# Attention score operands: two transfers of 72 partitions per quarter in place of eight, from repeated and overlapping sources, and stores issued one quarter ahead

## The chip, the core and the metric

The kernel runs on one core of one Trainium2 chip. The metric is the device time of one execution in microseconds (us), lower is better. The profile shows the engines TensorE (PE, with its weight loads as PEld), VectorE (DVE), ScalarE (ACT), GpSimd (POOL) and the queue of SyncE (SPq), which issues all the DMA transfers that matter here. The core has 16 DMA engines; a transfer is cut into parts that run on some or all of them.

## The reference, cut to what matters

Two decoder layers on x of shape (16, 128, 128): in each a self-attention stage, a stage on a context tensor and a feed-forward stage. The change touches only layer 1, whose first two stages are softmax attentions with 16 heads of 8 dimensions:

```
# L1_attn: 16 heads of 8, a causal window of 32
q, k, v = proj(hidden, Wq), proj(hidden, Wk), proj(hidden, Wv)
scores = einsum('bhqd,bhkd->bhqk', q, k) / sqrt(8) + bias
out = einsum('bhqk,bhkd->bhqd', softmax(scores), v)

# L1_xattn: keys and values from the context, a temperature for each head
qk = einsum('bhqd,bhkd->bhqk', Q, K)
...   # mean, max and variance of the scores go through a small MLP to t
out = einsum('bhqk,bhkd->bhqd', softmax(qk / (2 * t)), V)
```

## The kernel before, in words

The 2048 tokens (16 batches of 128) are worked in NC = 4 quarters of CT = 512 columns, that is 4 batches each. Layer 1 runs as blocks, one after the other: `attention_front` "a", `attention` "b" (masked), `attention_front` "c" (context), `temperatures`, `attention` "d", `ffn1`. A block ends when all its engines have ended their part.

`attention_front` computes q and k with the feature on the partition (128 partitions, 512 columns a quarter) and splits each number into PARTS = 3 bf16 pieces (high, middle, low), so that a bf16 product of the pieces keeps the precision: L1296 writes the high piece, L1321 the middle, L1324 the low one. The six pieces of quarter `c` lie in `K.q9[:, c, 0:6, :]`.

For the scores of one head, TensorE contracts over ROWS * PARTS = 72 partitions: nine blocks of 8 dimensions, every piece of q against every piece of k. So the pieces have to be laid out with (piece, dimension) on the partition and (head, token) along the row. SyncE does this through DRAM. `store_chunk` (L1331) writes the six pieces of a quarter to `part_dram`, 128 KB each. `spread_chunk` (L1338) waits for these stores (L1340) and loads two tiles back, `q9` and `k9`, each 72 partitions with rows of 8192 bf16 numbers (16 KB). The 24 rows (3 pieces x 8 dimensions) of q stand three times in `q9`, in groups of 24 partitions; in `k9` the three groups hold the pieces turned by 0, 1 and 2, so that all nine pairs meet. The table `RUNS` (L1176) lists the runs: three transfers of 24 rows for q, and 24, 16, 8, 8 and 16 rows for k. That is 8 loads with 144 rows, 2.36 MB, and 6 stores with 0.79 MB per quarter.

Quarter 0 is stored and loaded by the front's SyncE block (L1243 to L1247). Quarters 1 to 3 are done by the block that uses them (L1382 in `attention`, L1620 in `temperatures`), strictly in the order store(c), wait, load(c). The tiles of attention "d" are those that `temperatures` has used, so nothing is loaded for it. TensorE waits for the loads of a quarter before its first scores (`arrived`, L1454, L1651, L1652). In attention "b" a batch has two units of 8 heads: TensorE writes the mask (L1393) and the scores (L1399), VectorE takes the maximum (L1545) and subtracts it (L1548), ScalarE takes the exponential (L1475). In `temperatures` TensorE writes scores at L1639, VectorE takes the maximum at L1723.

Nothing plans or reorders the work: each engine runs what is written, in that order. All the DMAs are issued by SyncE, and what one issue puts on a DMA engine is worked there behind what was issued before.

Of the kernel before, what the change touches and what calls it, by code (L numbers as in the profile page):

```python
# [13 lines left out]
BF = mybir.dt.bfloat16  # L14
# [8 lines left out]
H = 16  # L23
HD = D // H
T = B * S
NC = 4
CT = T // NC
# [1021 lines left out]
def ffn0(nc, K, A, sem):  # L1049
# [9 lines left out]
    with ExitStack() as tmp:  # L1059
# [14 lines left out]
        with nc.Block() as block:  # L1074
# [50 lines left out]
            def _(dve):  # L1125
# [34 lines left out]
                for c in range(NC):  # L1160
                    ch = slice(c * CT, (c + 1) * CT)
                    V.tensor_scalar(big[:, :, ch], big[:, :, ch], sc[:, 3:4], MAGIC, ALU.mult, ALU.add).then_inc(s["hr"], 1)
                    if c % 2:
# [7 lines left out]
PARTS = 3  # L1171
ROWS = PARTS * HD

RUNS = ([(ROWS * g, 0, PARTS) for g in range(PARTS)],  # L1176
        [(0, 0, PARTS)] + [run for g in range(1, PARTS)
                           for run in ((ROWS * g, g, PARTS - g), (ROWS * g + HD * (PARTS - g), 0, g))])


def pipelined(eng, step, lag):


    for b in range(B + lag):
        step(b)


def pipelined_by_chunk(eng, step, lag, arrived):

    for c in range(NC):  # L1190
        arrived(c)
        for b in range(c * BC, (c + 1) * BC):
            step(b)
    for b in range(B, B + lag):
        step(b)
# [19 lines left out]
def attention_front(nc, K, A, sem, name, from_ctx, weights, biases):  # L1215
# [7 lines left out]
    with ExitStack() as tmp:  # L1223
# [14 lines left out]
        with nc.Block() as block:  # L1238
            @block.sync
            def _(sp):  # L1240
                if from_ctx:
                    sp.dma_start(ctok[:, :, :], A["ctx_1024"].rearrange("b t c -> t b c")).then_inc(s["ctx_loaded"], 16)
                for c in range(NC):  # L1243
                    sp.wait_ge(s["lo"], 2 * (c + 1))
                    if c == 0:
                        store_chunk(K, sp, 0)
                        spread_chunk(K, sp, 0)  # L1247
# [77 lines left out]
                                        op=ALU.subtract).then_inc(s["lo"], 1)  # L1325


CHUNK_SPREAD = 16 * sum(len(runs) for runs in RUNS)


def store_chunk(K, sp, c):  # L1331

    for i in range(2):
        for j in range(PARTS):
            sp.dma_start(K.part_dram[i][c, j].rearrange("d h t -> h d t"), K.q9[:, c, PARTS * i + j, :]).then_inc(K.stored[c], 16)


def spread_chunk(K, sp, c):  # L1338

    sp.wait_ge(K.stored[c], 16 * 2 * PARTS)  # L1340
    for i, t in enumerate((K.q9, K.k9)):
        for row, first, n in RUNS[i]:
            sp.dma_start(t[row:row + HD * n, c, :, :].rearrange("p h t -> p (h t)"),
                         K.part_dram[i][c, first:first + n].rearrange("j d h t -> (j d) (h t)")).then_inc(K.spread[c], 16)


def attention(nc, K, A, sem, name, spreading, banded, tempered, wo, bias):
# [8 lines left out]
    with ExitStack() as tmp:  # L1356
        def sb(nm, shape, dt=FP):
            return tmp.enter_context(nc.sbuf_tensor(name + nm, shape, dt))
        d = [sb(f"d{u}", [P, UH, S]) for u in range(2)]
# [18 lines left out]
        with nc.Block() as block:  # L1378
            if spreading:
                @block.sync  # L1380
                def _(sp):
                    for c in range(1, NC):  # L1382
                        store_chunk(K, sp, c)
                        spread_chunk(K, sp, c)

            @block.tensor
            def _(pe):
# [65 lines left out]
                if spreading:  # L1453
                    pipelined_by_chunk(pe, step, 3, lambda c: pe.wait_ge(K.spread[c], CHUNK_SPREAD))  # L1454
                else:
# [121 lines left out]
def temperatures(nc, K, A, sem):  # L1577
# [8 lines left out]
    with ExitStack() as tmp:  # L1586
        def sb(nm, shape, dt=FP):
            return tmp.enter_context(nc.sbuf_tensor("t_" + nm, shape, dt))
# [10 lines left out]
        t = sb("t_row", [1, 2, NH])  # L1599
# [7 lines left out]
        def by_unit(eng, step, lag, arrived=None):  # L1607

            for n in range(UNITS + lag):
                if arrived and n % (2 * BC) == 0 and 0 < n < UNITS:  # L1610
                    arrived(n // (2 * BC))
                step(n, n % 4)
# [4 lines left out]
        with nc.Block() as block:  # L1617
            @block.sync
            def _(sp):
                for c in range(1, NC):  # L1620
                    store_chunk(K, sp, c)
                    spread_chunk(K, sp, c)

            @block.tensor
            def _(pe):
                pe.wait_ge(s["minus"], 1)

                def step(n, m):
# [13 lines left out]
                    if unit(n - 1):  # L1642
# [7 lines left out]
                        last.then_inc(s["shifted"], 1)  # L1650
                pe.wait_ge(K.spread[0], CHUNK_SPREAD)  # L1651
                by_unit(pe, step, 1, lambda c: pe.wait_ge(K.spread[c], CHUNK_SPREAD))  # L1652

# [266 lines left out]
def program(nc, A, out):  # L1920
    with ExitStack() as ctx:
        def sb(name, shape, dt=FP):
            return ctx.enter_context(nc.sbuf_tensor(name, shape, dt))

        signals = []

        def sem(name):
            signals.append(nc.alloc_semaphore(name=name))
            return signals[-1]

        K = Chip()
        K.ps = ctx.enter_context(nc.psum_tensor("ps", [P, 8, 512], FP))
        K.bank = [K.ps[:, i, :] for i in range(8)]
        K.x = sb("x_res", [P, B, D])
        K.xn = sb("xn", [P, B, D])
        K.xnT = sb("xnT", [P, T])
        K.ln_st = sb("ln_st", [P, B, 6])
        K.ln_mv = sb("ln_mv", [P, B, 2])
        K.ln_rs = sb("ln_rs", [P, 2, B])
        K.gm = sb("gm", [P, 4])  # L1940

        K.w1T, K.w2T = sb("w1T", [P, F0], BF), sb("w2T", [P, F0 // P, D], BF)
        K.gateT, K.upT, K.downT = sb("gateT", [P, F1], BF), sb("upT", [P, F1], BF), sb("downT", [P, len(I_TILES), D], BF)
        K.sw8 = sb("sw8", [P, 12, 2])

        K.qkv_dram = [nc.dram_tensor(f"qkv_dram{i}", [B, D, S], FP, kind="Internal").ap() for i in range(3)]
        K.o_dram = nc.dram_tensor("o_dram", [B, D, S], FP, kind="Internal").ap()
        K.part_dram = [nc.dram_tensor(f"part_dram{i}", [NC, PARTS, HD, H, CT], BF, kind="Internal").ap() for i in range(2)]
        scan0 = ExitStack()
        with ExitStack() as c0:  # L1950
            constants_block(nc, ctx, scan0, c0, K, A, sem)
            K.tail = c0.enter_context(nc.sbuf_tensor("tail", [P, B, TAIL], FP))
            K.gb = c0.enter_context(nc.sbuf_tensor("gb", [P, 4, S], FP))
            K.npT = c0.enter_context(nc.sbuf_tensor("npT", [P, T], FP))
            K.heads = [c0.enter_context(nc.sbuf_tensor("heads_" + n, [P, 2, HD, S], FP)) for n in "kqv"]
            attn0_front(nc, K, A, sem)
            K.oT = c0.enter_context(nc.sbuf_tensor("oT", [P, B, S], FP))
            attn0_recurrence(nc, K, A, sem)
            attn0_out(nc, K, A, sem)
        xattn0(nc, K, A, sem)  # L1960
        scan0.close()
        ffn0(nc, K, A, sem)

        nc.clear_and_free_semaphores(signals)
        signals.clear()
        nc.all_engine_barrier()
        with ExitStack() as c1:
            K.q9 = c1.enter_context(nc.sbuf_tensor("q9", [P, NC, H, CT], BF))
            K.k9 = c1.enter_context(nc.sbuf_tensor("k9", [P, NC, H, CT], BF))
            K.v_tok = c1.enter_context(nc.sbuf_tensor("v_tok", [P, B, D], FP))  # L1970
            K.top_temper = c1.enter_context(nc.sbuf_tensor("top_temper", [P, 2 * B * H], FP))
            K.top, K.temper = K.top_temper[:, 0:B * H], K.top_temper[:, B * H:]
            K.qk_sum = c1.enter_context(nc.sbuf_tensor("qk_sum", [P, 2, B], FP))
            attention_front(nc, K, A, sem, "a", False, ("L1_attn_Wq", "L1_attn_Wk", "L1_attn_Wv"), None)
            attention(nc, K, A, sem, "b", spreading=True, banded=True, tempered=False, wo="L1_attn_Wo", bias=None)
            attention_front(nc, K, A, sem, "c", True, ("L1_xattn_Wq", "L1_xattn_Wk", "L1_xattn_Wv"),
                            ("L1_xattn_bq", "L1_xattn_bk"))
            temperatures(nc, K, A, sem)
            attention(nc, K, A, sem, "d", spreading=False, banded=False, tempered=True, wo="L1_xattn_Wo", bias=K.bo1)
        ffn1(nc, K, A, sem, out)  # L1980
# [17 lines left out]
```

## Time and profile before

| | |
|---|---|
| median of 3 runs | 1049.2 us (1048.07 to 1050.82) |
| the profiled execution's own time | 1051.69 us |
| its span | 1050.0 us |
| PE / DVE / ACT / POOL busy | 576.4 / 687.6 / 457.1 / 190.5 us |
| mean granted clock of TensorE | 0.711 of full speed |
| front "a", attention "b" | 564.8 to about 727 us of the span |
| front "c", `temperatures` | about 729 to about 890 us |
| moved by DMA | 41.45 MB, mean 39 GB/s |
| SyncE waiting for stores (L1343) | 102.9 us in 8 waits |

The page gives shares over the whole span, but each block has its own limit. Layer 0 has little DMA traffic; the transfers of this change lie between 581 and 690 us and between 749 and 850 us of the span. The rows further down are read in those two stretches. Times in the timeline are from the start of the span, in us; "idle before" names what an engine waited for.

### The profile page before, as it was taken

Reading aid. Unit: us, or ns where it says so; the run is one execution under the profiler, and the core shown is the slowest. Engines: PE = TensorE matmul, PEld = TensorE weight load, DVE = VectorE, ACT = ScalarE, POOL = GpSimd, SP = SyncE. Lnnn points to the kernel's source line nnn. Section 1 sums busy time; section 2 is a strip of 40 time slices with the busy share of each in tenths; the row PEclk is TensorE's granted clock in tenths of the full one; section 3 lists DMA queues with packets and bytes.
Section 4 is the critical chain, followed back from the end, with each engine's and each line's share of the span. In section 5 each row is a group of like instructions: output and inputs, shape, how many; then the busy total and the mean of one; then the engine's idle time right before and its main releaser. Section 6 shows DMA issues by size and latency. Waiting matters only on the chain. (4 is left out here: it accounts for less than half of the span.)

```text
span 1050.0 us, 12277 instructions
## 1 busy us (share of the span) xinstructions
PE 576.4 (55%) x3728; PEld 371.2 (35%) x3728; DVE 687.6 (65%) x2124; ACT 457.1 (44%) x894; POOL 190.5 (18%) x244
## 2 busy tenths in 40 slices
PE   4784100000006865557546377897838885899644
PEld 2362100000005344446413255675424441666511
DVE  5875999999986323211576466796727885455487
ACT  3351335443331311121153445675626764688634
POOL 7500000000000000000000000000017884777400
PEclk9888555555557855555656778899868997899955
DMA  2007300000003000000000677701377710000001
GB/s 62 1 0 252 77 0 1 1 1 0 1 24 97 1 0 0 1 0 1 0 1 0 117 125 123 119 2 32 75 129 135 128 26 0 2 2 2 1 0 40
DMA packets 28372, 41.45 MB, mean 39 GB/s; under 512 B 5970, under 2 KB 24338, under 8 KB 26642
## 3 DMA queue, kind: packets, MB, share of 16 engines
q1 hardware_dynamic: 28306, 40.66, 18.9%
q8 instruction: 30, 0.49, 0.2%
q14 instruction: 36, 0.29, 0.1%
HBM read 29.12 MB, written 11.53 MB: 39 GB/s over the span
## 5 line engine op out<-in xcount | busy, mean ns | idle before, releaser
L606 ACT ACTIVATE r_decayed<-r_hist,gb 128x64 f32<-128x64 f32 x256 | 75.3, 340 | 117.9 <-DVE r_hist L729 117.3
L785 PE MATMUL ps<-ident,xn 128*128 128x128 f32 x16 | 3.6, 422 | 201.0 <-PEq L564 201.0
L904 PE MATMUL ps<-x_gs,WT 128*128 128x16 f32 x254 | 76.3, 381 | 52.2 <-DVE x_gs L989 52.2
L989 DVE TENSOR_TENSOR x_gs<-x_state,x_gate 128x16 f32<-128x16 f32 x127 | 23.5, 185 | 118.4 <-ACT x_state L944 118.4
L904 PEld LDWEIGHTS ps<-x_gs,WT 128*128 128x128 f32 x254 | 63.5, 309 | 73.6 <-DVE x_gs L989 71.9
L1483 ACT ACTIVATE xn<-ps 128x512 f32<-128x512 f32 x128 | 72.7, 593 | 33.6 <-PE ps L1411 33.5
L944 ACT ACTIVATE x_state<-ps 128x16 f32<-128x16 f32 x128 | 23.5, 183 | 127.4 <-PE ps L904 119.8
L785 PEld LDWEIGHTS ps<-ident,xn 128*128 128x128 f32 x16 | 3.3, 227 | 201.2 <-issue 201.2
L1648 PE MATMUL ps<-top_temper,t_minus_ident 128*128 128x512 f32 x128 | 68.9, 663 | 1.4 <-DVE top_temper L1723 1.2
L1525 POOL TENSOR_TENSOR dd<-dd,top_temper 128x1024 f32<-128x1024 f32 x32 | 60.6, 1897 | 16.0 <-DVE dd L1548 14.5
L1545 DVE TENSOR_REDUCE btop_t<-ps 128x8 f32<-128x1024 f32 x32 | 39.2, 1223 | 36.2 <-PE ps L1399 36.1
L1723 DVE TENSOR_REDUCE top_temper<-ps 128x8 f32<-128x1024 f32 x32 | 38.9, 1217 | 29.0 <-PE ps L1639 29.0
L1702 POOL TENSOR_TENSOR t_zf<-t_e 128x512 f32<-128x512 f32 x32 | 40.7, 1272 | 85.1 <-ACT t_e L1678 85.1
L1548 DVE TENSOR_TENSOR dd<-ps,top_temper 128x1024 f32<-128x1024 f32 x32 | 39.0, 1220 | 25.6 <-PE ps L1399 23.6
L1509 POOL MEMSET bv<- 128x1024 f32 x1 | 1.0, 951 | 275.6 <-POOLq L1238 275.6
L1678 ACT ACTIVATE t_e<-ps 128x1024 f32<-128x1024 f32 x32 | 32.7, 1023 | 40.3 <-PE ps L1648 39.7
L765 POOL MEMSET o_rt<- 128x512 f32 x1 | 0.5, 524 | 273.4 <-POOLq L564 273.4
L1399 PE MATMUL ps<-k,q 72*128 72x128 bf16 x512 | 49.0, 234 | 1.2 <-PEq L1617 0.8
L715 DVE TENSOR_TENSOR r_prod<-r_hist,r_kbt 128x72 f32<-128x72 f32 x256 | 47.6, 228 | 0.0
L729 DVE TENSOR_TENSOR r_hist<-r_decayed,r_outer 128x64 f32<-128x64 f32 x256 | 45.8, 221 | 0.6 <-DVE r_hist L729 0.4
L720 DVE TENSOR_REDUCE r_err<-r_prod 128x8 f32<-128x72 f32 x256 | 45.7, 221 | 0.0
L723 DVE TENSOR_TENSOR r_outer<-r_err,oT 128x64 f32<-128x64 f32 x256 | 45.1, 219 | 0.0
(376 smaller groups left out, 1562.1 us busy)
## 6 DMA issues: line engine op xcount, KB each, us to landing
q<-part_dram SPq DMA_DIRECT2D x24, 384.0 KB
part_dram<-q SPq DMA_DIRECT2D x48, 128.0 KB, 11.3
k<-part_dram SPq DMA_DIRECT2D x16, 256.0 KB
qkv_dram<-f_qkv SPq DMA_DIRECT2D x3, 1024.0 KB, 5.2
k<-part_dram SPq DMA_DIRECT2D x8, 384.0 KB
k<-part_dram SPq DMA_DIRECT2D x16, 128.0 KB
heads_k<-qkv_dram SPq DMA_DIRECT2D x1, 1024.0 KB, 7.8
heads_v<-qkv_dram SPq DMA_DIRECT2D x1, 1024.0 KB, 10.0
```

The costliest lines, as they stand in the source:

```text
L606: nc.scalar.activation(decayed[:, h, :, :], hist[:, t, h, :, 0:HD], ACT.Copy, scale=gam[:, h, t:t + 1]).then_inc(s["decayed"], 1)
L715: V.tensor_tensor(out=prod[:, h, :, :], in0=hist[:, t, h, :, :], in1=kbt[:, t, h, :].unsqueeze(1).to_broadcast([P, HD, W]), op=ALU.mult).t ...
L720: V.tensor_reduce(err[:, h, :], prod[:, h, :, :], AX.X, ALU.add).then_inc(s["step"], 1)
L723: V.tensor_tensor(out=outer[:, h, :, :], in0=err[:, h, :].unsqueeze(2).to_broadcast([P, HD, HD]), in1=kt[:, t, h, :].unsqueeze(1).to_broad ...
L729: V.tensor_tensor(out=hist[:, t + 1, h, :, 0:HD], in0=decayed[:, h, :, :], in1=outer[:, h, :, :], op=ALU.add).then_inc(s["step"], 1)
L904: nc.tensor.matmul(K.bank[t // TC][:, (t % TC) * B:(t % TC + 1) * B], K.wt["L0_xattn_A"], gs[:, t % 2, :], start=False, stop=True, skip_gr ...
L1399: last = nc.tensor.matmul(bank[:, j * S:(j + 1) * S], q9, k9, start=not banded, stop=True, skip_group_check=True)
L1483: nc.scalar.activation(et[g // 2][:, at:at + 4, :].rearrange("p h k -> p (h k)"), K.bank[TURN_BANK[g]][:, :], ACT.Relu).then_inc(s["turned ...
L1525: nc.gpsimd.tensor_tensor(out=d[u][:, :, :], in0=d[u][:, :, :], in1=K.temper[:, b * H + u * UH:b * H + (u + 1) * UH].unsqueeze(2).to_broad ...
L1545: V.tensor_reduce(top[:, u, :], scores_of(u), AX.X, ALU.max).then_inc(s["top"], 1)
L1648: last = nc.tensor.matmul(K.bank[2 * m1 + a][:, :], minus[:, :], tops, start=False, stop=True, skip_group_check=True)
L1702: g.tensor_tensor(out=zf[u][:, :, :], in0=e[u][:, :, 0:S // 2], in1=e[u][:, :, S // 2:], op=ALU.add).then_inc(s["folded"], 1)
```

## The change

`RUNS` goes. The DRAM copy of q is `q_dram`, and that of k is `k_dram`, with five pieces instead of three (0, 1, 2, 0, 1), so that the three turned groups are three overlapping windows of it, each 24 rows long and one piece (8 rows) further on. The load of a tile is one transfer: the destination is 72 partitions with a row of 8192 each, the source an access pattern of three dimensions, 3 x 24 x 8192. Its outer step is 0 for q (the same 24 rows three times) and 8 rows for k. The stores of a quarter are 8 instead of 6. In `attention` "b" and in `temperatures` the stores of quarter c + 1 are issued before the wait and the loads of quarter c.

```diff
--- before.py
+++ after.py
@@ -1173,11 +1173,6 @@
 
 
 
-RUNS = ([(ROWS * g, 0, PARTS) for g in range(PARTS)],
-        [(0, 0, PARTS)] + [run for g in range(1, PARTS)
-                           for run in ((ROWS * g, g, PARTS - g), (ROWS * g + HD * (PARTS - g), 0, g))])
-
-
 def pipelined(eng, step, lag):
 
 
@@ -1325,23 +1320,25 @@
                                         op=ALU.subtract).then_inc(s["lo"], 1)
 
 
-CHUNK_SPREAD = 16 * sum(len(runs) for runs in RUNS)
+CHUNK_SPREAD = 16 * 2
+K_COPIES = (0, 1, 2, 0, 1)
 
 
 def store_chunk(K, sp, c):
 
-    for i in range(2):
-        for j in range(PARTS):
-            sp.dma_start(K.part_dram[i][c, j].rearrange("d h t -> h d t"), K.q9[:, c, PARTS * i + j, :]).then_inc(K.stored[c], 16)
+    for j in range(PARTS):
+        sp.dma_start(K.q_dram[c, j].rearrange("d h t -> h d t"), K.q9[:, c, j, :]).then_inc(K.stored[c], 16)
+    for at, j in enumerate(K_COPIES):
+        sp.dma_start(K.k_dram[c, at].rearrange("d h t -> h d t"), K.q9[:, c, PARTS + j, :]).then_inc(K.stored[c], 16)
 
 
 def spread_chunk(K, sp, c):
 
-    sp.wait_ge(K.stored[c], 16 * 2 * PARTS)
-    for i, t in enumerate((K.q9, K.k9)):
-        for row, first, n in RUNS[i]:
-            sp.dma_start(t[row:row + HD * n, c, :, :].rearrange("p h t -> p (h t)"),
-                         K.part_dram[i][c, first:first + n].rearrange("j d h t -> (j d) (h t)")).then_inc(K.spread[c], 16)
+    sp.wait_ge(K.stored[c], 16 * (PARTS + len(K_COPIES)))
+    row = H * CT
+    for t, src, turn in ((K.q9, K.q_dram[c], 0), (K.k9, K.k_dram[c], HD * row)):
+        windows = bass.AP(src.tensor, src.offset, [[turn, PARTS], [row, ROWS], [1, row]])
+        sp.dma_start(t[0:PARTS * ROWS, c, :, :].rearrange("p h t -> p (h t)"), windows).then_inc(K.spread[c], 16)
 
 
 def attention(nc, K, A, sem, name, spreading, banded, tempered, wo, bias):
@@ -1379,8 +1376,10 @@
             if spreading:
                 @block.sync
                 def _(sp):
+                    store_chunk(K, sp, 1)
                     for c in range(1, NC):
-                        store_chunk(K, sp, c)
+                        if c + 1 < NC:
+                            store_chunk(K, sp, c + 1)
                         spread_chunk(K, sp, c)
 
             @block.tensor
@@ -1617,8 +1616,10 @@
         with nc.Block() as block:
             @block.sync
             def _(sp):
+                store_chunk(K, sp, 1)
                 for c in range(1, NC):
-                    store_chunk(K, sp, c)
+                    if c + 1 < NC:
+                        store_chunk(K, sp, c + 1)
                     spread_chunk(K, sp, c)
 
             @block.tensor
@@ -1945,7 +1946,8 @@
 
         K.qkv_dram = [nc.dram_tensor(f"qkv_dram{i}", [B, D, S], FP, kind="Internal").ap() for i in range(3)]
         K.o_dram = nc.dram_tensor("o_dram", [B, D, S], FP, kind="Internal").ap()
-        K.part_dram = [nc.dram_tensor(f"part_dram{i}", [NC, PARTS, HD, H, CT], BF, kind="Internal").ap() for i in range(2)]
+        K.q_dram = nc.dram_tensor("q_dram", [NC, PARTS, HD, H, CT], BF, kind="Internal").ap()
+        K.k_dram = nc.dram_tensor("k_dram", [NC, len(K_COPIES), HD, H, CT], BF, kind="Internal").ap()
         scan0 = ExitStack()
         with ExitStack() as c0:
             constants_block(nc, ctx, scan0, c0, K, A, sem)
```

The first place is SyncE's part of `attention_front` "a", quarter 0 (a store is `part_dram<-q9`, a load `q9<-part_dram` or `k9<-part_dram`; the branches are the block's ends). Before:

```order
L1239 UNCONDITIONAL_BRANCH
L1335 DMA part_dram0<-q9 16x8x512 x3
L1335 DMA part_dram1<-q9 16x8x512 x3
L1343 DMA q9<-part_dram0 24x8192 x3
L1343 DMA k9<-part_dram1 24x8192
L1343 DMA k9<-part_dram1 16x8192
L1343 DMA k9<-part_dram1 8x8192 x2
L1343 DMA k9<-part_dram1 16x8192
L1238 UNCONDITIONAL_BRANCH
```

The same place now:

```order
L1234 UNCONDITIONAL_BRANCH
L1330 DMA q_dram<-q9 16x8x512 x3
L1332 DMA k_dram<-q9 16x8x512 x5
L1341 DMA q9<-q_dram 72x1x8192
L1341 DMA k9<-k_dram 72x1x8192
L1233 UNCONDITIONAL_BRANCH
```

Six stores and eight loads have become eight stores and two loads.

The second place is SyncE's part of attention "b", quarters 1 to 3 (it stands in the same way in `temperatures`). Before, its start:

```order
L1335 DMA part_dram0<-q9 16x8x512 x3
L1335 DMA part_dram1<-q9 16x8x512 x3
L1343 DMA q9<-part_dram0 24x8192 x3
L1343 DMA k9<-part_dram1 24x8192
L1343 DMA k9<-part_dram1 16x8192
L1343 DMA k9<-part_dram1 8x8192 x2
L1343 DMA k9<-part_dram1 16x8192
L1335 DMA part_dram0<-q9 16x8x512 x3
L1335 DMA part_dram1<-q9 16x8x512 x3
```

And now:

```order
L1330 DMA q_dram<-q9 16x8x512 x3
L1332 DMA k_dram<-q9 16x8x512 x5
L1330 DMA q_dram<-q9 16x8x512 x3
L1332 DMA k_dram<-q9 16x8x512 x5
L1341 DMA q9<-q_dram 72x1x8192
L1341 DMA k9<-k_dram 72x1x8192
L1330 DMA q_dram<-q9 16x8x512 x3
L1332 DMA k_dram<-q9 16x8x512 x5
L1341 DMA q9<-q_dram 72x1x8192
L1341 DMA k9<-k_dram 72x1x8192
```

The stores of quarters 1 and 2 now stand ahead of the loads of quarter 1, and those of quarter 3 ahead of the loads of quarter 2. No other engine's instructions move.

## Rows read from the trace of the kernel before

**Rows 1.** Who waited for whom: TensorE, attention "b"; us in total, times, longest.

```profile
PE ps L1411 <- issue: 6.4, 2, 3.2
PE ps L1393 <- DMA k<-part_dram: 27.4, 2, 23.7
```

**Rows 2.** The same, TensorE, `temperatures`.

```profile
PE ps L1639 <- DMA k<-part_dram: 29.1, 4, 18.6
```

**Rows 3.** Timeline, SyncE, attention "b": start, us, line, out<-in, count.

```profile
581.85 3.85 SPq L1335 DMA_DIRECT2D part_dram<-q  x6
587.46 1.14 SPq L1343 DMA_DIRECT2D q<-part_dram  x3
588.64 1.83 SPq L1343 DMA_DIRECT2D k<-part_dram  x5
...
591.54 3.74 SPq L1335 DMA_DIRECT2D part_dram<-q  x6
611.63 1.53 SPq L1343 DMA_DIRECT2D q<-part_dram  x3
```

**Rows 4.** Timeline, TensorE, starts after the waits, and quarter 3 of "b".

```profile
610.42 0.61 PE L1393 MATMUL ps<-bandmask,identb 128*128 128x512 bf16 x1 [23.67 <-DMA k<-part_dram]
...
635.59 0.61 PE L1393 MATMUL ps<-bandmask,identb 128*128 128x512 bf16 x1 [3.69 <-DMA k<-part_dram]
...
693.74 0.39 PE L1393 MATMUL ps<-bandmask,identb 128*128 128x512 bf16 x1
```

**Rows 5.** Timeline, VectorE, the maxima after a wait and without one.

```profile
637.51 1.22 DVE L1545 TENSOR_REDUCE btop_t<-ps 128x8 f32<-128x1024 f32 x1 [4.84 <-PE ps L1399]
642.63 1.22 DVE L1545 TENSOR_REDUCE btop_t<-ps 128x8 f32<-128x1024 f32 x1 [0.77 <-PE ps L1399]
...
694.84 1.22 DVE L1545 TENSOR_REDUCE btop_t<-ps 128x8 f32<-128x1024 f32 x1 [0.25 <-PE ps L1399]
...
697.76 1.23 DVE L1545 TENSOR_REDUCE btop_t<-ps 128x8 f32<-128x1024 f32 x1
```

**Rows 6.** DMA, the six stores (581:587.4), then the loads of quarter 0 (587.4:611.5).

```profile
DMA packets 864, 0.79 MB, mean 123 GB/s; under 512 B 96, under 2 KB 864, under 8 KB 864
q1 hardware_dynamic: 864, 0.79, 44.9%
...
DMA packets 1105, 3.16 MB, mean 131 GB/s; under 512 B 192, under 2 KB 960, under 8 KB 960
```

**Rows 7.** Busy time by stretch; the last three columns are clock, DMA share, GB/s.

```profile
587.46:588.38 0.92, 0.00 (x0) 0.00 (x0) 0.92 (x2) 0.92 (x2) 0.00 (x0) 1.00 0.00 0
588.38:608.80 20.42, 0.00 (x0) 0.00 (x0) 2.68 (x6) 1.32 (x2) 1.63 (x4) 0.56 0.84 137
98.50:100.60 2.10, 0.00 (x0) 0.00 (x0) 1.87 (x2) 1.38 (x2) 0.00 (x0) 0.50 1.07 428
```

**Rows 8.** Timeline, SyncE, front "c" and `temperatures`.

```profile
749.25 3.77 SPq L1335 DMA_DIRECT2D part_dram<-q  x6
754.83 1.12 SPq L1343 DMA_DIRECT2D q<-part_dram  x3
...
763.68 3.73 SPq L1335 DMA_DIRECT2D part_dram<-q  x6
```

**Rows 9.** Timeline, TensorE, `temperatures`, first and last quarter.

```profile
776.84 1.86 PE L1639 MATMUL ps<-k,q 72*128 72x128 bf16 x16 [18.57 <-DMA k<-part_dram]
...
849.46 0.62 PE L1639 MATMUL ps<-k,q 72*128 72x128 bf16 x8 [3.92 <-DMA k<-part_dram]
```

## The prediction, written before the changed kernel was run

> **What bounds the kernel now.** I read who waits for whom first, then the timeline, then the DMA views. In attention "b" TensorE waits twice for the loads of a quarter, 27.4 us in all: 23.7 us for quarter 0 and 3.7 us for quarter 1 [rows 1]; after that VectorE sets the pace, one unit in about 2.9 us (694.84 to 697.76) [rows 5]. In `temperatures` it waits four times, 29.1 us in all: 18.6 for quarter 0 and 10.5 for the other three [rows 2]. So the loads end last at the head of both stages, and in `temperatures` at every quarter. What matters is how long the loads of one quarter (a pair of tiles, 144 rows of 16 KB) take, and what stands in front of them.
>
> For quarter 0 of "b" the first load is issued at 587.46 [rows 3] and TensorE starts at 610.42 [rows 4]: 22.96 us. In the first 0.92 us nothing moves, then traffic runs for 20.42 us [rows 7], and 1.62 us pass until TensorE runs. So a pair costs 20.4 us of traffic plus 2.5 us fixed.
>
> **On how many engines a transfer runs.** This decides the case. The rows of a transfer are 16 KB, the stores' 1 KB, so the packets under 512 B are neither; they must be the small writes by which each engine tells that its part has landed. Six stores alone leave 96 of them, 16 each [rows 6]. The second stretch has 192: take off 96 for the next six stores, and 96 are left for eight loads. If every load ran on 16 engines it would be 128. Loads of 24, 16 and 8 rows on 12, 16 and 8 engines give 4 x 12 + 2 x 16 + 2 x 8 = 96, exactly. So a load is cut into equal parts along its rows, and into as many as divide them, up to 16.
>
> The new loads have 72 partitions on one side, but a source written as 3 x 24 x 8192 on the other. Whatever cuts them must cut both sides in the same places. If it looks at the outermost count only, as the 24, 16 and 8 suggest, the only cut common to 72 and 3 is 3 parts: both new loads run on three engines, 24 rows on each. The Trainium skill says this outright (DMA: Bandwidth & Descriptors, "Why a DMA increments its semaphore by 16 and not by 1"): the number of engines is the largest up to 16 that divides the slowest dimension, other than 1, of both access patterns; by that rule 3 engines here, and the trace's 96 agrees with it. The Trainium skill's "Rules for kernel authors" on the same page warn that a leading repeat of c copies in the source confines the whole DMA to c engines.
>
> **The cost, part by part.**
>
> 1. A pair on three engines. Each engine gets 2 x 24 rows, 786 KB. What can one engine move? When 16 of them load tiles of 128 partitions without hindrance they move 428 GB/s [rows 7], 26.8 GB/s each, or 0.61 us for a 16 KB row. 48 rows then take 29.3 us. The other bound is the rate that the loads of before reach: 2.36 MB in 20.42 us on some 12 engines is 9.6 GB/s each, and at that a pair would take 82 us. I take 29.3: in the old loads 8 to 16 engines wrote into the same few partitions at once, three engines with 24 partitions apart cannot crowd like that, and no row can be faster than 0.61 us. A pair grows from 20.4 to 29.3 us.
>
> The Trainium skill (SBUF — State Buffer, "Door 1: The DMA port swizzle") gives the reason for the old rate: 16 ports, 4 neighbouring partitions on one and those 32 further on again. By it each of the eight old loads puts 4 rows on every port it touches, 8 x 4 x 0.61 = 19.5 us, close to the 20.4 measured, and the three new streams stay on three different ports.
>
> 2. Two more stores per quarter, on the path for quarter 0. Six take 3.85 us to issue, 0.64 each, and the wait ends 1.76 us later [rows 3]: eight cost 1.3 us more, once per stage.
>
> 3. The stores on the three engines. Six stores were 768 packets of 1 KB; their stretch of 6.4 us has 44.9% of 16 engines busy [rows 6], so 0.060 us a packet. Eight stores put 64 packets on each engine, 3.8 us. On the three loaded engines they stand in line with the loads. Two sets lie between the loads of quarters 0 and 1, and one between 1 and 2. The order is loads 0, stores 1, stores 2, loads 1, stores 3, loads 2, loads 3. While SyncE waits for stores 1 to land and issues loads 1 (1.6 + 0.9 us), stores 2 keep the engines busy (3.8 us), so the three never run dry. That is what issuing ahead gives: before, loads 1 were issued at 611.63 [rows 3], 2.8 us after the traffic of loads 0 had ended.
>
> Stage "b": stores 0 issued from 581.85 to 587.0, landed 588.75, first packet 589.67. Quarter 0 reaches TensorE at 589.67 + 29.3 + 1.6 = 620.6 (before 610.42). Quarter 3 at 589.67 + 4 x 29.3 + 3 x 3.8 + 1.6 = 719.9. A quarter takes VectorE 8 x 2.9 = 23 us, less than the 33 us or 29 us between arrivals, so TensorE waits at every quarter, and the last arrival sets the end. Before, TensorE began quarter 3 at 693.74 without a wait [rows 4]: +26.2 us. After a wait the pipeline restarts: from TensorE's start to the second maximum it took 7.04 us (635.59 to 642.63) against 4.02 us without one (693.74 to 697.76) [rows 4, 5]: +3.0 us. Together +29.2 us. The two waits of 3.2 us at L1411 [rows 1] fall inside other waits now and give nothing back.
>
> Stage `temperatures`: stores 0 from 749.25, issued in 5.0 us, landed at 756.1, first packet 757.0 [rows 8]. Quarter 3 reaches TensorE at 757.0 + 117.2 + 11.4 + 1.6 = 887.2; before it did so at 849.46, after a wait as well [rows 9]: +37.7 us. The stores of quarter 1 are issued from 763.68 as before, long before the engines are free, so that block's entry hides them.
>
> 4. Attention "d", the fronts, layer 0 and `ffn1` are untouched: nothing else reads these tiles or queues behind them.
>
> **Sum.** +29.2 + 37.7 = +66.9 us on the profiled execution's 1051.69 us: 1118.6 us. That execution lies 2.5 us above the median of 1049.2, so against the median I expect 1116 us, 6% slower.
>
> **The rivals.**
>
> A. The cut is finer, and the change does what its words say. If only the 72 partitions counted, each load would run on 12 engines (72 has no larger divisor up to 16). A pair then has 12 rows per engine, 7.3 us at best and 20.4 us at the old rate; I take 12. Quarter 0 comes 8.4 - 1.3 = 7.1 us earlier in both stages (-14.2), the wait of 3.7 for quarter 1 and the 10.5 in `temperatures` go: -28.4 us, 1021 us against the median. For it: two large loads instead of eight small ones, no idle gap. Against it: the source's outer count is 3, and nothing in the trace shows a transfer cut along an inner dimension. It decides from the point where a pair takes less than 19 us. The Trainium skill's section on the port swizzle, named above, would put such a pair at 9.8 us or more (8 rows of both tiles on a port), and the time at 1017 us or more.
>
> B. Three engines, but slower: reading the same rows three times at once, or a single stream waiting on each 16 KB row. At half the free rate a pair takes 58.6 us; each us of a pair counts four times per stage, eight in all: 8 x 29.3 = 234 us more, 1350 us. For it: the old loads reached 9.6 GB/s per engine. Against it: at 428 GB/s an engine in a stream of its own reaches 26.8.
>
> C. A step of 0 is dropped from q's source: q's load runs on 12 engines and k's on 3, about 21 us a pair. TensorE starts 1.9 us later, the later quarters arrive about 4 to 5 us later: some +9 us, 1058 us. Nothing in the trace speaks for it; 3 in 100.
>
> **How the numbers follow.** My forecast has 0.82, A 0.10, B 0.05, C 0.03. The time is the forecast's, 1116 us. Its own spread is that of the pair's time: from 25.5 us (stores cheaper, 1085) to 35 us (22 GB/s per engine, 1162). The range 1085 to 1165 leaves out A, C and nearly all of B, 18 in 100. About 0.3%, 3 us, is what a measurement of this kernel can tell from no change. Faster by more than that is A, 0.10, and a share of what I have not thought of, 0.11; within it 0.02 (between A and C); slower 0.87.
>
> **What the changed kernel's profile would show.** The page's DMA line falls to 1 or 2 tenths in both stages, with GB/s near 80 where it was 120 to 140. In the stretch of a pair the packets under 512 B number 6, not 96. TensorE waits for the loads at all four quarters of both stages: about 34 us for quarter 0 of "b" where it was 23.7, then about 14, 7 and 3. The first scores of "b" start near 620.6 and those of `temperatures` about 29 + 11 us later than at 776.84. SyncE's waits for stores grow to some 30 us each. Should TensorE start before 610 us, or the DMA share in the loads stay above 0.5, the cut is not into three and the forecast is wrong; if the pair is 3 engines wide but much above 30 us, step 1's rate is wrong.

## The result and the profile after

The changed kernel takes 1116.83 us (median of 4 runs, 1115.54 to 1117.57), the kernel before 1050.01 us in runs beside it: a ratio of 1.0633, 95% interval 1.0604 to 1.0661. It is 6.3% slower; 1116 us had been forecast. The profiled execution's span grew from 1050.0 to 1115.8 us, +65.8. Where some runs of a kernel lay more than 1.5% above its fastest, as in the first set of experiments below, the ratios leave those runs out.

The page of the changed kernel, its totals (busy us, share of the span, instructions), DMA share in tenths in 40 slices, and packets:

```profile
span 1115.8 us, 12245 instructions
PE 577.5 (52%) x3728; PEld 371.8 (33%) x3728; DVE 687.6 (62%) x2124; ACT 457.5 (41%) x894; POOL 190.5 (17%) x244
...
DMA  2008200000021000000003421101342110000001
...
DMA packets 29955, 43.53 MB, mean 39 GB/s; under 512 B 5506, under 2 KB 25922, under 8 KB 28226
```

The compute engines have no more work: VectorE is busy for 687.6 us as before, TensorE for 577.5 (576.4 before). Nearly all of the 66 us is waiting. In the stretches of the loads the DMA engines are *less* busy than before, 0 to 4 tenths where it was up to 7, though the loads take longer. That is what a transfer on few engines looks like.

TensorE's waits for the loads (us in total, times, longest), first in attention "b", then in `temperatures`:

```profile
PE ps L1392 <- DMA k<-k_dram: 61.1, 4, 34.8
...
PE ps L1640 <- DMA k<-k_dram: 64.0, 4, 30.5
```

They were 27.4 and 29.1 us [rows 1, 2]: +68.6 us together, where the span grew by 65.8. The timeline of TensorE at the four arrivals of attention "b", and at the first and last of `temperatures`:

```profile
622.70 0.61 PE L1392 MATMUL ps<-bandmask,identb 128*128 128x512 bf16 x1 [34.77 <-DMA k<-k_dram]
...
658.25 0.61 PE L1392 MATMUL ps<-bandmask,identb 128*128 128x512 bf16 x1 [14.18 <-DMA k<-k_dram]
...
690.20 0.61 PE L1392 MATMUL ps<-bandmask,identb 128*128 128x512 bf16 x1 [6.73 <-DMA k<-k_dram]
...
720.22 0.61 PE L1392 MATMUL ps<-bandmask,identb 128*128 128x512 bf16 x1 [5.40 <-DMA k<-k_dram]
...
817.35 1.87 PE L1640 MATMUL ps<-k,q 72*128 72x128 bf16 x16 [30.45 <-DMA k<-k_dram]
...
914.14 1.03 PE L1640 MATMUL ps<-k,q 72*128 72x128 bf16 x8 [8.17 <-DMA k<-k_dram]
```

The last two arrivals of "b" are 30.0 us apart: one pair of loads with nothing else between. The same stretch in the busy-time view (last three columns: clock, DMA share, GB/s):

```profile
690.00:719.00 29.00, 24.62 (x288) 17.83 (x288) 21.34 (x24) 18.47 (x28) 1.18 (x4) 0.91 0.19 79
```

A share of 0.19 is 3 of 16 engines, all the time. 79 GB/s on three engines is 26.3 GB/s each, close to the 26.8 GB/s of an engine in an unhindered load [rows 7].

**The count of engines, exactly.** The page's "under 512 B" tells on how many engines the loads ran, since the stores are the only other transfers of the program that the change touches. The same line of the page of before:

```profile
DMA packets 28372, 41.45 MB, mean 39 GB/s; under 512 B 5970, under 2 KB 24338, under 8 KB 26642
```

After: 64 stores x 16 = 1024, and 16 loads x 3 = 48, so 5506 leaves 4434 for the rest of the program. Before: 48 x 16 = 768 for stores and 8 x 96 = 768 for loads, so 5970 leaves 4434 too. With 12 engines per load the page would have read 5650. The first experiment below reads just that.

### The profile page after: what moved, and what is told of

Its sections match the earlier page's. It is cut to its first block and busy times, and to the rows that moved or that the text cites. A ratio compares the mean times of both kernels' runs of the same rounds, so it can differ in the third digit from the quotient of the medians.

```text
span 1115.8 us, 12245 instructions
## 1 busy us (share of the span) xinstructions
PE 577.5 (52%) x3728; PEld 371.8 (33%) x3728; DVE 687.6 (62%) x2124; ACT 457.5 (41%) x894; POOL 190.5 (17%) x244
## 2 busy tenths in 40 slices
DMA packets 29955, 43.53 MB, mean 39 GB/s; under 512 B 5506, under 2 KB 25922, under 8 KB 28226
## 3 DMA queue, kind: packets, MB, share of 16 engines
q1 hardware_dynamic: 29890, 42.76, 11.4%
## 5 line engine op out<-in xcount | busy, mean ns | idle before, releaser
L904 PEld LDWEIGHTS ps<-x_gs,WT 128*128 128x128 f32 x254 | 63.5, 308 | 73.7 <-DVE x_gs L989 71.9
L1679 ACT ACTIVATE t_e<-ps 128x1024 f32<-128x1024 f32 x32 | 32.8, 1024 | 77.4 <-PE ps L1649 76.9
L1524 POOL TENSOR_TENSOR dd<-dd,top_temper 128x1024 f32<-128x1024 f32 x32 | 60.6, 1897 | 16.0 <-DVE dd L1547 14.4
L1392 PE MATMUL ps<-bandmask,identb 128*128 128x512 bf16 x64 | 26.9, 421 | 62.2 <-DMA k<-k_dram 61.1
L1640 PE MATMUL ps<-k,q 72*128 72x128 bf16 x256 | 22.8, 242 | 64.0 <-DMA k<-k_dram 64.0
L1398 PE MATMUL ps<-k,q 72*128 72x128 bf16 x512 | 48.4, 232 | 1.2 <-PEq L1616 0.8
L1474 ACT ACTIVATE be<-bd 128x1024 f32<-128x1024 f32 x32 | 33.7, 1053 | 34.9 <-DVE bd L1547 34.9
L1640 PEld LDWEIGHTS ps<-k,q 72*128 72x128 bf16 x256 | 19.5, 109 | 84.7 <-issue 48.6
```

The costliest lines, as they stand in the source:

```text
L904: nc.tensor.matmul(K.bank[t // TC][:, (t % TC) * B:(t % TC + 1) * B], K.wt["L0_xattn_A"], gs[:, t % 2, :], start=False, stop=True, skip_gr ...
L1398: last = nc.tensor.matmul(bank[:, j * S:(j + 1) * S], q9, k9, start=not banded, stop=True, skip_group_check=True)
L1524: nc.gpsimd.tensor_tensor(out=d[u][:, :, :], in0=d[u][:, :, :], in1=K.temper[:, b * H + u * UH:b * H + (u + 1) * UH].unsqueeze(2).to_broad ...
L1640: last = nc.tensor.matmul(K.bank[2 * m + a][:, j * S:(j + 1) * S], q9, k9, start=True, stop=False, skip_group_check=True)
```

## The experiments

Ratios are to the kernel before, run in turn on the same chip; the brackets are 95% intervals. The experiments were run in two sets, and the changed kernel itself was in neither. In both sets the runs of the kernel before spread more (1040 to 1059 us and 1042 to 1054 us), so the intervals are wider. Kernels of different sets are compared by their ratios.

### Exchanging the source's two outer dimensions

```diff
-        windows = bass.AP(src.tensor, src.offset, [[turn, PARTS], [row, ROWS], [1, row]])
+        windows = bass.AP(src.tensor, src.offset, [[row, ROWS], [turn, PARTS], [1, row]])
```

> The changed kernel with the two outer dimensions of the load's source exchanged: 24 x 3 x 8192 in place of 3 x 24 x 8192. The 72 partitions then hold (piece, dimension, turn) instead of (turn, piece, dimension), in both tiles alike, so the scores are the same sums. Bytes, issues, waits and order stay. My theory (the cut goes by the outermost counts, here 24 and 72): 12 engines per load, 24 small completion writes for the pair instead of 6, a pair's traffic in 7.3 us (engines alone) to about 12 us instead of 29.3; TensorE starts attention b some 18 us earlier than in the changed kernel; the waits at quarters 1 to 3 of both stages go or fall under 2 us. Time about 1021 us, 0.97 of the kernel before. Rival, the overlapping or repeated reads themselves are slow, or one large transfer is slow: the pair stays near 29 us and the time at 1117 us.

Measured: 1012.98 us, ratio 0.9679 (0.9611 to 0.9747). The same bytes in the same two transfers, about 100 us faster than the changed kernel (0.9679 against 1.0633). Its page's count and its waits:

```profile
DMA packets 30099, 43.54 MB, mean 43 GB/s; under 512 B 5650, under 2 KB 26066, under 8 KB 28370
```

```profile
PE ps L1392 <- DMA k<-k_dram: 18.3, 1, 18.3
...
PE ps L1640 <- DMA k<-k_dram: 11.3, 1, 11.3
```

5650 = 4434 + 1024 + 16 x 12: every load runs on 12 engines. The busy-time view of a stretch of attention "b" in which only loads run says the same, a share of 0.75, that is 12 of 16 engines:

```profile
629.50:641.00 11.50, 11.50 (x153) 8.45 (x156) 10.72 (x13) 9.27 (x15) 0.59 (x2) 1.00 0.75 181
```

One wait is left per stage, for quarter 0. In attention "b" the first load is issued at 589.87 and TensorE starts at 606.15, 16.3 us later; less the 2.5 us fixed, the pair's traffic is 13.7 us. That is a little above my 7.3 to 12 us, and far from 29. The theory stands. The rivals fall: the reads still repeat and overlap, and the transfers are still two large ones, yet the pair is fast. The time came out 8 us under the 1021 us expected.

### Three loads of 24 in place of one of 72

The number of completions that TensorE waits for, `CHUNK_SPREAD`, becomes `16 * 2 * PARTS` with it.

```diff
-        windows = bass.AP(src.tensor, src.offset, [[turn, PARTS], [row, ROWS], [1, row]])
-        sp.dma_start(t[0:PARTS * ROWS, c, :, :].rearrange("p h t -> p (h t)"), windows).then_inc(K.spread[c], 16)
+        for g in range(PARTS):
+            windows = bass.AP(src.tensor, src.offset + g * turn, [[row, ROWS], [1, row]])
+            sp.dma_start(t[ROWS * g:ROWS * (g + 1), c, :, :].rearrange("p h t -> p (h t)"), windows).then_inc(K.spread[c], 16)
```

> The changed kernel with each load of 72 partitions issued as three loads of 24 (the three windows of its source), six loads per quarter. Stores, DRAM layout and order stay. Theory of the cut: 12 engines per load, so 72 small completion writes for the six, and the time of the changed kernel's loss goes. How long the six take tells engines from partitions: if only engines count, 6 x 2 rows x 0.61 = 7.3 us, as in the kernel with exchanged dimensions; if each load is held by the few partitions it writes (eight old loads took 20.4 us, 2.5 each), 6 x 2.5 = 15 us. I expect 15 us, and 1030 us in all, 0.98 of the kernel before. Rival, the repeated source is slow: no better than 1117 us.

Measured: 1015.32 us, ratio 0.9695 (0.9626 to 0.9764). Its page's count and its first start:

```profile
DMA packets 30484, 43.54 MB, mean 43 GB/s; under 512 B 6034, under 2 KB 26450, under 8 KB 28754
```

```profile
607.11 0.61 PE L1393 MATMUL ps<-bandmask,identb 128*128 128x512 bf16 x1 [18.89 <-DMA k<-k_dram]
```

6034 = 4434 + 1024 + 48 x 12. The first of the six loads is issued at 590.22: 16.9 us to TensorE's start, 14.4 us of traffic, where 15 had been expected of "each load is held by the partitions it writes, 2.5 us" and 7.3 of "only engines count". Eight loads took 20.4 us, 2.55 each; six take 14.4, 2.4 each. By the Trainium skill (SBUF — State Buffer, "Door 1: The DMA port swizzle") four neighbouring partitions share a port, and those 32 further on lie on it again; by that each such load puts four rows on every port it reaches, which makes an estimate of 4 x 0.61 = 2.44 us, and this trace agrees with it.

Is it the partitions that set the pace? The engine count alone does not: 12 rows per engine at 0.61 us would be 7.3 us. Nor is it a pause between loads, for the twelve engines are not idle: with only loads running (632 to 644 us of this trace) the DMA share is 0.75 again, at 169 GB/s, so each of 12 busy engines moves 14.1 GB/s, one row in 1.16 us. With the wide loads exchanged it is 181 GB/s, 15.1 each, one row in 1.09 us; on three engines it was 26.3, 0.62 us. A row takes longer when 12 engines work at once on these tiles, though 16 engines on 128 partitions kept 26.8 GB/s each [rows 7]. That fits engines which meet on the same partitions, as the prediction argued for the old loads, but no run changed the partitions alone, so a limit on the DRAM side is not excluded.

Six loads of 24 are within noise of two of 72 on 12 engines: six transfers or two hardly matters here. In time the kernel was 15 us faster than the 1030 us expected, though the loads took what was expected: only the waits for quarter 0 are left (18.9 and 14.3 us). What made up the other 15 us of that forecast stays open.

### q's load alone exchanged

```diff
+        outer = [[turn, PARTS], [row, ROWS]] if turn else [[row, ROWS], [turn, PARTS]]
-        windows = bass.AP(src.tensor, src.offset, [[turn, PARTS], [row, ROWS], [1, row]])
+        windows = bass.AP(src.tensor, src.offset, outer + [[1, row]])
```

> The changed kernel with the two outer dimensions exchanged for q's load alone; k's load keeps 3 x 24 x 8192. The rows of the two tiles then no longer match, so the scores are other numbers; the work is the same. It is the mixed case: one load on 12 engines, one on 3. Theory: each load is paid by its own cut, 6 to 7 us for q (half of the 13.6 that the pair takes with both exchanged) and 14.7 us for k, about 21 us a pair, and 15 completion writes. By eight times 8 us less than the changed kernel's 29.3 and a floor where TensorE no longer waits for later quarters: about 1058 us, 1.005 of the kernel before, between the two extremes. Rival, the repeated source (step 0, which q alone has) was what made the pair slow: then q's exchange would bring nearly all of it back, about 1020 us.

This kernel computes other scores, since the rows of its two tiles no longer match; only its time is used.

Measured: 1052.84 us, ratio 1.0062 (1.0039 to 1.0085), 1.005 expected. Its page's count and TensorE's first start in "b":

```profile
DMA packets 30027, 43.53 MB, mean 42 GB/s; under 512 B 5578, under 2 KB 25994, under 8 KB 28298
```

```profile
609.59 0.63 PE L1399 MATMUL ps<-k,q 72*128 72x128 bf16 x4 [26.31 <-DMA k<-k_dram]
```

5578 = 4434 + 1024 + 8 x 12 + 8 x 3. The loads are issued at 585.38, 24.2 us before: 21.7 us of traffic, against 13.7 with both exchanged and 29.3 to 30.0 with none. Half of each is 6.9 + 14.8 = 21.7: each load pays for its own cut. Had the step of 0, which only q has, made the pair slow, the pair would be near 14 us.

### The stores issued ahead, in three settings

This is the other half of the change. First alone, on the kernel before (the same edit stands in `attention` and in `temperatures`):

```diff
+                    store_chunk(K, sp, 1)
                     for c in range(1, NC):
-                        store_chunk(K, sp, c)
+                        if c + 1 < NC:
+                            store_chunk(K, sp, c + 1)
                         spread_chunk(K, sp, c)
```

> The kernel before with one part of the change alone: the stores of quarter c + 1 issued ahead of the wait and the loads of quarter c, in both stages. The eight loads, six stores and the DRAM layout stay. It prices issuing ahead by itself. Theory: between two quarters the DMA engines no longer idle for some 3 us, so the waits of 3.7 us (attention b) and of 3.6, 3.0 and 3.9 us (temperatures) fall: 5 to 10 us gained, 1041 us, ratio 0.992. Rival, stores ahead stand in the way: the two sets ahead of the loads of quarter 1 delay them by as much as the gap was, and the time stays at 1050.

Measured: 1042.11 us (median of all ten runs), ratio 0.9906 (0.986 to 0.9952), as expected: about 10 us gained, 5 to 15 by the interval. Which waits gave it is not shown.

Then undone in the changed kernel (the edit above, reversed):

> The changed kernel with its other part undone: stores of quarter c right before the wait and the loads of quarter c, as in the kernel before; the two wide loads and eight stores stay. Theory: the three engines now run dry while the stores of a quarter land and its loads start (about 2.5 to 5 us per quarter, 3 quarters per stage, in both stages), less the stores of one more quarter that no longer stand before the loads of quarter 1 (3.8 us): +4 to +8 us in all against the changed kernel, about 1123 us. Rival, the loss came from the stores issued ahead (they hold up SyncE's queue): undoing it brings the time back well below 1117 us.

Measured: 1131.63 us, ratio 1.0813 (1.0735 to 1.0891), where the changed kernel has 1.0633: some 19 us more by the ratios (10 to 28), 14.8 us by the medians of the two sets, where 4 to 8 had been expected. The traces bear out some 15: TensorE's waits for the loads are 67.2 and 72.7 us, where they were 61.1 and 64.0. SyncE's timeline in "b":

```profile
658.72 0.74 SPq L1341 DMA_DIRECT2D q<-q_dram  x1
...
693.69 0.73 SPq L1341 DMA_DIRECT2D q<-q_dram  x1
```

The loads of one quarter follow those of the last after 35.0 us, 5.7 more than the traffic of a pair: the stores behind the loads, their landing, and the start. With stores ahead the arrivals are 35.6, 32.0 and 30.0 us apart (above). The direction was right and the sum was not: 2.5 to 5 us for three quarters in two stages, less 3.8 per stage, is 7 to 22, not 4 to 8. The rival, that the stores ahead had caused the loss, falls: they had made it smaller.

Last, undone where both loads have exchanged dimensions:

> The kernel with exchanged dimensions (both loads on 12 engines), but with the stores of quarter c right before the wait and loads of quarter c, as in the kernel before. It prices issuing ahead where the cut is good. A quarter then costs 5.1 us to issue the stores, 1.8 to land, 0.9 to start and 13.6 for the pair, 21.4 us in a row, about what VectorE needs for a quarter of attention b (23 us) and a little over what temperatures takes (20 us). Theory: the later quarters are just covered in attention b and short by 1 to 3 us each in temperatures: 1018 us, 5 us more than with stores ahead. Rival, the gap counts in full, as with the wide loads (14.8 us there): 1028 us. Other rival, no difference.

Measured: 1012.8 us, ratio 0.9667 (0.961 to 0.9724), against 0.9679 with stores ahead: the second rival, no difference. The intervals alone, 6 us to either side, would not tell it from the 5 us expected; the traces do. TensorE waits for the loads once per stage, 18.1 and 11.4 us, as with stores ahead (18.3 and 11.3), and not at all for quarters 1 to 3. SyncE issues the loads of quarters 1, 2 and 3 at 611.24, 630.35 and 650.37, 19 to 20 us apart, under the 23 us that attention "b" takes for a quarter; in `temperatures`, at 757.69, 777.57 and 796.60, they just keep up too.

Issuing ahead closes a gap between loads. It is worth some 15 us where the loads end last at every quarter, about 10 us where they nearly do, and nothing that shows once they are covered.

### A version that beats both: the first quarter's stores as each piece is written

With the exchange in place, quarter 0 is the only wait left, so its stores are the next lever. In both fronts, with a `store_chunk` that takes the pieces to store:

```diff
-                for c in range(NC):
-                    sp.wait_ge(s["lo"], 2 * (c + 1))
-                    if c == 0:
-                        store_chunk(K, sp, 0)
-                        spread_chunk(K, sp, 0)
+                for piece, made in enumerate(("hi", "mid", "lo")):
+                    sp.wait_ge(s[made], 2)
+                    store_chunk(K, sp, 0, (piece,))
+                spread_chunk(K, sp, 0)
+                for c in range(1, NC):
+                    sp.wait_ge(s["lo"], 2 * (c + 1))
```

> The kernel with exchanged dimensions, and in both fronts the stores of quarter 0 issued piece by piece as each piece is written (high, then middle, then low), instead of all eight after the last. The DMA work is the same. TensorE's wait for quarter 0 is the last large wait that the loads cause (18.3 us in attention b, 11.3 in temperatures). The high pieces of quarter 0 are written 3 to 4 us before the low ones, so 3 of the 8 issues (two thirds of a microsecond each) and up to 3 more move off the path: 2.5 to 4 us in each stage, 1006 us in all. Rival, the stores landing is what counts, not their issue: 1 us in each, 1011 us.

Measured: 1005.79 us, ratio 0.9606 (0.9557 to 0.9655), 1006 expected. SyncE's timeline in front "a", and VectorE's writing of the low pieces of quarter 0:

```profile
578.62 0.61 SPq L1331 DMA_DIRECT2D q_dram<-q  x1
...
585.62 0.88 SPq L1342 DMA_DIRECT2D q<-q_dram  x1
```

```profile
579.98 1.29 DVE L1320 TENSOR_TENSOR q<-af,q 128x512 bf16<-128x512 f32 x2
```

The low pieces are complete at 581.27. By then four of the eight stores are out and the fifth is being issued; the first load follows 4.35 us after the low pieces. In the exchanged kernel the first store goes out only when the low pieces are complete (582.92), and the first load 6.95 us after them (589.87). That is 2.6 us gained, and 3.0 us in front "c" by the same reading, within the 2.5 to 4 us expected; the rival, 1 us in each, falls. TensorE's waits for quarter 0 fall from 18.3 to 16.3 us and from 11.3 to 7.7 us; one wait of 1.5 us for a later quarter comes back in `temperatures`. So the traces show some 4 to 6 us. The medians differ by 7 us from the kernel of the same set with its loads exchanged and its stores in order (1004.3 to 1008.1 against 1011.3 to 1016.0 us); that 1006 was hit to 0.2 us is luck.

This is the fastest of the kernels run, 3.9% under the kernel before and about 108 us under the changed one.

## Why the prediction was right, point by point

The mechanism held: three engines per load, at their free rate, ending last at every quarter of both stages. Several terms of the sum were somewhat off and partly cancel, and one forecast about SyncE was wrong.

- **Three engines per load** (predicted from the 96 small writes and the source's outer count): shown. 5506 against 5970, a share of 0.19, and the exchange of two dimensions in the source, which brings 12 engines back. By the Trainium skill (DMA: Bandwidth & Descriptors, "Why a DMA increments its semaphore by 16 and not by 1") the number is the largest up to 16 that divides the slowest dimension, other than 1, of both sides; the counts met here (24 and 24, 16 and 16, 8 and 8 before; 72 and 3; 72 and 24) all agree with it.
- **29.3 us per pair**: 30.0 us between the last two arrivals of "b", at 26.3 GB/s per engine. The other bound, 82 us at the old rate, played no part: a row that takes 1.1 us or more with 12 engines at work took 0.62 us with three.
- **Two more stores ahead of quarter 0, 1.3 us**: the eight took 5.1 us to issue. The front of the profiled execution began 1.2 us later than before (583.03 against 581.85 [rows 3]), from something ahead of it; TensorE's start, 622.70, less that is 621.5, against 620.6 predicted.
- **Three store sets, 3.8 us each in the three loaded queues**: too large. The arrivals are 35.6, 32.0 and 30.0 us apart, 97.5 in all, where 3 x 29.3 + 11.4 made 99.3. Above 29.3 us a pair, two sets cost 6.2 us and one 2.7. Part of that is the pair itself, 30.0 us: four pairs were set 2.8 us too short, and the three store sets some 3.6 us too long. The two misses nearly cancel, which is luck.
- **+29.2 us in attention "b"**: the second maximum of quarter 3 stands at 726.52, before at 697.76 [rows 5]: +28.8, of which 1.2 came from ahead of the front, so +27.6. The restart went from 720.22 to 726.52, 6.3 us instead of 7.04, so its term of 3.0 us was 0.7 us too much.

```profile
726.52 1.22 DVE L1544 TENSOR_REDUCE btop_t<-ps 128x8 f32<-128x1024 f32 x1 [0.30 <-PE ps L1398]
```

- **+37.7 us in `temperatures`**: the last arrival moved from 849.46 [rows 9] to 914.14, +64.7; less the 28.8 before it, +35.9. So the two stages cost 63.5 us, where the sum had 66.9; the rest of the 65.8 came from ahead of the first stage (1.2) and from behind the last arrival (1.1), which the sum did not have. The hit to within 1 us on the median is closer than its parts.
- **Waits of 34, 14, 7 and 3 us**: 34.8, 14.2, 6.7 and 5.4.
- **A DMA line of 1 or 2 tenths**: only in the later part of each stage. In two slices of each, where stores run beside the loads, it is 3 and 4 tenths.
- **SyncE's waits for stores of some 30 us each**: wrong. They are 16.4 us in six waits, where they had been 102.9 in eight. The time went into the issues themselves, as SyncE's waits and its timeline show:

```profile
SPq L1341 <- DMA k_dram<-q: 16.4, 6, 4.6
```

```profile
594.63 20.25 SPq L1332 DMA_DIRECT2D k_dram<-q  x5
```

Five stores that take 3.2 us to issue elsewhere took 20.25. I had taken it that SyncE can always issue at once. It hardly cost anything here: after the last stalled issue (623.28) the loads of quarter 1 still waited for their stores until 625.47, and those of quarter 2 were issued at 653.26, 5 us before quarter 1 had reached TensorE.
- **Rival A's price** for a 12-engine cut was 1021 us. The exchange ran at 1013 and a ratio of 0.968; A's 1021 against 1049.2 is 0.973, so it was 5 us too cautious. The pair (13.7 us) was slower than A's 12, but the pauses at L1411 [rows 1], which A had not counted, are gone: no wait of TensorE for "issue" of that size is left in "b" of the exchanged kernel. C's 1058 us for the mixed case, a ratio of 1.008, came out at 1.0062.

## What to carry to other kernels

A DMA's shape is part of its speed: before two transfers are called better than eight, look at the outermost count on *both* sides, for the number of engines used here was the largest up to 16 that divides both, and an outer repeat or window count of 3 left 13 of 16 engines without a part of the load. Where the order of rows is free, as it is along a contraction, put the large count outermost and let the repeat be the inner step: one exchange took this kernel from 6.3% slower to 3.2% faster. In a profile the sign is a low DMA share beside a long wait for a transfer. The count of the smallest packets gives the number of engines exactly, where nothing else in that count changes.

## What the runs showed of the hardware that I had not expected

An issue of SyncE can stall behind a few loaded DMA engines while most of the 16 have little to do. In the changed kernel the stores behind the wide loads went out one per 4.2 to 4.8 us, while the DMA share was 0.28, of which the three loaded engines are 0.19. 4.8 us is about the time in which a loaded engine works off eight rows of 16 KB (8 x 0.61 = 4.9), and a store of 128 rows of 1 KB puts eight packets on each of 16 engines:

```profile
596.09 4.82 SPq L1332 DMA_DIRECT2D k_dram<-q  x1
600.96 4.21 SPq L1332 DMA_DIRECT2D k_dram<-q  x1
605.21 4.82 SPq L1332 DMA_DIRECT2D k_dram<-q  x1
```

I read this as a queue of the loaded engines that is full, where eight places must come free before the next store can be issued. That is inferred from the two times alone; how long the queue is was not measured.

Twelve engines on 72 partitions need 13.7 us for a pair, where 12 rows at 0.61 us would be 7.3 us: each row takes longer, though none of the twelve is idle. Whether the shared partitions cause it, as the 2.4 us of a load of 24 suggests, and why the two wide loads are not faster than the six narrow ones by more than 0.7 us, stays open: no run separated which engines meet on which partitions.
